# One decoder layer in float32 on eight cores: K pieces as native float32 products, a fixed work order per engine, and the splits taken off GpSimd

### What does this kernel compute?

```python
x = x + attn(layernorm(x))            # one head of 128: qkv = h @ Wqkv + bqkv; softmax(q k^T / sqrt(128)) v @ Wo + bo
h = layernorm(x)                      # cross-attention, 32 heads of 128, keys and values from ctx (128 x 512)
hn = rmsnorm(h) * ln_w
q, k, v = hn @ w_q.T, ctx @ w_k.T, ctx @ w_v.T              # each weight 4096 x 512
score = where(mask, einsum('qhd,khd->hqk', q, k) + position_bias, -inf)
x = x + h + (softmax(score) (masked to 0) applied to v).reshape(128, 4096) @ w_out.T
h = layernorm(x)                      # FFN: a base product and 8 LoRA experts, the best 2 weighted by a router
mid = einsum('sd,edr->ser', h, lora_A) * top2_weights(softmax(h @ router_W.T))
x = x + h @ base_W.T + 2 * einsum('ser,erd->sd', mid, lora_B)
```

### Which lines change?

- All eight K pieces are multiplied as they are loaded, as native float32 products of 128 x 128 x 128, 16 to a piece; the result is already transposed, so the K transposes go. K is neither cast nor subtracted. Q, V and O stay split in three passes.
- The own attention and the FFN are native float32 too. The FFN multiplies the unnormalised rows and corrects with column sums of its weights, which are formed ahead of the end.
- ScalarE makes all the high parts, VectorE all the low parts and the normalisation of the probabilities. GpSimd keeps the bias masks and small work.
- Each engine has its own written-out order. K0 is loaded and multiplied first. The raw pieces (overwritten by their low parts) have eight slots, the high parts five of their own; product banks are three and transposes share one.
- The given rows are spread over the partitions by one-row products, and the last O piece is computed in two column halves, each followed by its part of the residual and the transposes.

```diff
-PIECES = ([(k, g) for g in range(2) for k in "KV"]
...
+PIECES = [
+    ("K", 0), ("K", 1), ("V", 0), ("K", 2), ("V", 1), ("Q", 0), ("V", 2), ("K", 3), ("Q", 1), ("V", 3), ("O", 0),
+    ("K", 4), ("Q", 2), ("V", 4), ("O", 1), ("K", 5), ("Q", 3), ("V", 5), ("O", 2), ("K", 6), ("Q", 4), ("V", 6),
+    ("O", 3), ("K", 7), ("Q", 5), ("V", 7), ("Q", 6), ("Q", 7), ("O", 4), ("O", 5), ("O", 6), ("O", 7),
+]
...
-SLOTS = 6
-LEAD = 2
-FFN_FROM = 22
...
-HIGH_BY = shared_out(lambda i, h: "dve" if h == 1 and i and i % 4 == 0 else "act")
-LOW_BY = shared_out(lambda i, h: "pool" if (h == 1 and i % 4 and i < LAST) or (i, h) == (0, 0) else "dve")
...
+NATIVE = frozenset([("K", 0), ("K", 1), ("K", 2), ("K", 3), ("K", 4), ("K", 5), ("K", 6), ("K", 7)])
+SPLIT = [piece for piece in PIECES if piece not in NATIVE]
+RAW_RING = 8
+HIGH_RING = 5
+PRODUCT_RING = 3
...
+FFN_FROM = 25
...
+TENSOR_ORDER = [
+    ("warm_up", 6, False), ("given",), ("project", "K", 0, 0), ("warm_up", 5, True), ("own_rows",),
+    ("project", "K", 0, 1), ("own_qkv",), ("own_scores",), ("project", "K", 1, 0), ("own_turn",),
+    ("project", "K", 1, 1), ("own_weigh",), ("project", "V", 0, 0), ("own_out",), ("project", "V", 0, 1),
+    ("project", "V", 0, 2), ("project", "K", 2, 0), ("project", "K", 2, 1), ("cross_rows",), ("project", "V", 1, 0),
+    ("project", "V", 1, 1), ("project", "V", 1, 2), ("project", "Q", 0, 0), ("project", "Q", 0, 1),
+    ("project", "Q", 0, 2), ("project", "V", 2, 0), ("project", "V", 2, 1), ("turn", "Q", 0), ("project", "V", 2, 2),
...
+VECTOR_ORDER = [
+    ("ctx",), ("own_norm",), ("own_qkv",), ("own_scores",), ("own_turn",), ("low", 0, 0), ("low", 0, 1), ("own_out",),
+    ("mask",), ("cross_norm",), ("low", 1, 0), ("low", 1, 1), ("cross_rows",), ("low", 2, 0), ("low", 2, 1),
+    ("low", 3, 0), ("low", 3, 1), ("turn", "Q", 0), ("low", 4, 0), ("scores", 0), ("low", 4, 1), ("low", 5, 0),
...
+POOL_ORDER = [
+    ("constants",), ("own_norm",), ("biased",), ("cross_norm",), ("cross_rows",), ("bias_mask", 0), ("bias_mask", 1),
+    ("bias_mask", 2), ("bias_mask", 3), ("bias_mask", 4), ("bias_mask", 5), ("bias_mask", 6), ("bias_mask", 7),
+    ("ffn_sums",), ("ffn",),
+]
...
+        raw_at = [region(PIECE) for _ in range(RAW_RING)]
+        raw = [put(f"raw{i}", at, [P, PIECE]) for i, at in enumerate(raw_at)]
+        low_part = [put(f"low{i}", at, [P, PIECE], F32R) for i, at in enumerate(raw_at)]
+        high_part = [sb(f"high{i}", [P, PIECE], F32R) for i in range(HIGH_RING)]
...
+            sp.dma_start(given_row[:, :], given_rows[:, 2 * P:]).then_inc(given_loaded, 16)
+            sp.dma_start(ctx_raw[:, :], ctx_t).then_inc(ctx_loaded, 16)
+            sp.dma_start(raw[0][:, 0:HALF_PIECE], weights[0][:, 0:HALF_PIECE]).then_inc(first_half_loaded, 16)
             sp.dma_start(x_rows[:, :], x).then_inc(x_loaded, 16)
-            sp.dma_start(qkv_raw[:, :], w_qkv).then_inc(qkv_loaded, 16)
-            sp.dma_start(given[:, :], given_rows).then_inc(given_loaded, 16)
-            sp.dma_start(ctx_raw[:, :], ctx_t).then_inc(ctx_loaded, 16)
-            fetch(0)
-            sp.dma_start(wo_raw[:, :], w_o).then_inc(wo_loaded, 16)
...
-            def low(i, h):
-                by, count = LOW_BY[i, h]
-                if by == "pool":
-                    pool.wait_ge(hi_ready[HIGH_BY[i, h][0]], HIGH_BY[i, h][1])
-                    at, s = cols(h, HALF_PIECE), i % SLOTS
-                    pool.tensor_tensor(slot[s][1][:, at], slot_raw[s][:, at], slot[s][0][:, at].bitcast(F32),
-                                       ALU.subtract).then_inc(lo_ready["pool"], 1)
-            def ffn_split(n):
-                pool.wait_ge(ffn_hi_ready, n + 1)
-                at = slice(FFN_AT[n], FFN_AT[n + 1])
-                pool.tensor_tensor(ffn_s[1][:, at], ffn_raw[:, at], ffn_s[0][:, at].bitcast(F32),
-                                   ALU.subtract).then_inc(ffn_lo_ready, 1)
...
+            def given_spread():
+                pe.wait_ge(ones_ready, 1)
+                pe.wait_ge(given_loaded, 16)
+                for to, at in GIVEN_PARTS:
+                    ins = pe.matmul(to[:, 0:at.stop - at.start], ones[0:1, :], given_row[:, at], start=True, stop=True)
+                ins.then_inc(given_done, 1)
...
+                for part, to in enumerate((SCORES, WEIGHED)):
+                    for c in range(KC):
+                        ins = pe.matmul(to[:, 0:P], qkv_w[:, QKV * c + P * part:QKV * c + P * (part + 1)],
+                                        rows_t[:, cols(c)], start=c == 0, stop=c == KC - 1)
+                    ins.then_inc(own_qk_done, 1)
...
+            def native(kind, g, h):
+                i, n = POSITION[kind, g], PRODUCT[kind, g]
+                s, to = i % RAW_RING, PRODUCT_BANK[n % PRODUCT_RING]
+                if h == 0:
+                    after(pe, product_taken, n - PRODUCT_RING + 1)
+                    pe.wait_ge(ctx_loaded, 16)
+                    if i == 0:
+                        pe.wait_ge(first_half_loaded, 16)
+                if i or h:
+                    pe.wait_ge(raw_loaded[s], 16 * (i // RAW_RING + 1))
                 for c in range(2 * h, 2 * h + 2):
+                    for head in range(GROUP):
+                        ins = pe.matmul(to[:, cols(head)], raw[s][:, C * c + P * head:C * c + P * (head + 1)],
+                                        ctx_raw[:, cols(c)], start=c == 0 and head == 0,
+                                        stop=c == KC - 1, skip_group_check=True)
                 if h:
                     ins.then_inc(piece_done, 1)
+            def operands(kind, g):
+                if kind == "O":
+                    return OUT, ot[g % 2]
+                return PRODUCT_BANK[PRODUCT[kind, g] % PRODUCT_RING], cross_s if kind == "Q" else ctx_s
+            def split_piece(kind, g, part):
+                i, n = POSITION[kind, g], SPLIT_NO[kind, g]
+                to, lhs = operands(kind, g)
+                high, low = high_part[n % HIGH_RING], low_part[i % RAW_RING]
+                if part == 0:
+                    if kind == "O":
+                        pe.wait_ge(ot_lo_ready, g + 1)
+                    else:
+                        after(pe, product_taken, PRODUCT[kind, g] - PRODUCT_RING + 1)
+                        if kind == "Q":
+                            pe.wait_ge(cross_lo_ready, 1)
+                        else:
+                            pe.wait_ge(ctx_lo_ready, 1)
+                if part < 2:
+                    pe.wait_ge(hi_ready, 2 * n + part + 1)
+                    for c in range(2 * part, 2 * part + 2):
+                        first = c == 0 and (kind != "O" or g == 0)
+                        pe.matmul(to[:, :], lhs[0][:, cols(c)], high[:, cols(c, C)], start=first, stop=False,
+                                  skip_group_check=True)
+                        pe.matmul(to[:, :], lhs[1][:, cols(c)], high[:, cols(c, C)], start=False, stop=False,
+                                  skip_group_check=True)
+                    return
+                for c in range(KC):
+                    if c % 2 == 0:
+                        pe.wait_ge(lo_ready, 2 * n + c // 2 + 1)
+                    ins = pe.matmul(to[:, :], lhs[0][:, cols(c)], low[:, cols(c, C)], start=False,
+                                    stop=c == KC - 1 and kind != "O", skip_group_check=True)
+                ins.then_inc(piece_done, 1)
+            def project(kind, g, part):
+                (native if (kind, g) in NATIVE else split_piece)(kind, g, part)
...
+            def last():
+                g = GROUPS - 1
+                i, n = POSITION["O", g], SPLIT_NO["O", g]
+                lhs, high, low = ot[g % 2], high_part[n % HIGH_RING], low_part[i % RAW_RING]
+                pe.wait_ge(hi_ready, 2 * n + 2)
+                pe.wait_ge(lo_ready, 2 * n + 2)
+                pe.wait_ge(ot_lo_ready, g + 1)
+                pe.wait_ge(product_taken, len(PRODUCTS))
+                for half, to in enumerate(LAST_OUT):
+                    for c in range(KC):
+                        of = slice(C * c + C // 2 * half, C * c + C // 2 * (half + 1))
+                        pe.matmul(to[:, 0:C // 2], lhs[0][:, cols(c)], high[:, of], start=c == 0, stop=False,
+                                  skip_group_check=True)
+                        pe.matmul(to[:, 0:C // 2], lhs[1][:, cols(c)], high[:, of], start=False, stop=False,
+                                  skip_group_check=True)
+                        ins = pe.matmul(to[:, 0:C // 2], lhs[0][:, cols(c)], low[:, of], start=False,
+                                        stop=c == KC - 1, skip_group_check=True)
+                        if half and c == 2:
+                            turn_half(0)
+                    ins.then_inc(out_half_done, 1)
...
+            def ffn_ones():
+                pe.wait_ge(ffn_summed, 1)
+                pe.wait_ge(consts_ready, 1)
+                pe.wait_ge(product_taken, len(PRODUCTS))
```

(176 more changed lines are left out.)

546 lines of the change are left out of this document (235 added, 311 removed).

### What did one profiled run look like?

How to read it: one execution, slowest core, us unless ns; L and a number is a source line. 1 busy time by engine, 2 the same in 40 slices (tenths; PEclk the granted TensorE clock), 3 DMA queues, 4 the chain that set the end, 5 groups by cost and what they waited for, 6 DMA issues and landing times.

```text
span 173.0 us, 2105 instructions; the slowest of 8 cores (165.0 to 173.0 us)
## 1 busy us (share of the span) xinstructions
PE 146.5 (85%) x730; PEld 118.8 (69%) x730; DVE 134.7 (78%) x145; ACT 99.1 (57%) x181; POOL 102.2 (59%) x56
## 2 busy tenths in 40 slices
PE   5979699647899799639979984999799789999992
PEld 5954488434788598429858863798578668888971
DVE  1357859999999586996599978977985999793742
ACT  2354864482558559802974559358267963996110
POOL 2135547798652998890385759619916953209900
PEclk9999579987999999996999999699999999999999
DMA  6999999998807999999199879954999994000001
GB/s 159 248 303 326 309 326 352 311 332 315 227 15 161 258 309 320 349 339 350 44 294 224 261 271 243 301 237 99 240 294 333 320 347 193 0 0 4 0 0 61
DMA packets 7212, 39.23 MB, mean 227 GB/s; under 512 B 929, under 2 KB 1185, under 8 KB 2978
## 3 DMA queue, kind: packets, MB, share of 16 engines
q1 hardware_dynamic: 7202, 39.10, 73.1%
HBM read 38.84 MB, written 0.26 MB: 226 GB/s over the span
## 4 chain that ended last, share of the span: by engine, by line
PE 30%; DVE 27%; DMA 16%; issue 10%; ACT 9%; POOL 6%; SPq 1%; DVEq 0%; ACTq 0%
DMA w<-in_weights 16%; DVE w_lo L826 14%; PE bank L460 6%; PE bank L462 6%; PE bank L461 6%; ACT w_hi L664 5%; POOL w_lo L428 4%; DVE w_hi L819 4%; PE bank L574 4%; ACT probs L689 3%; PE bank L560 3%; POOL probs L447 2%; DVE hidden L748 2%; PE bank L503 1%; PE bank L466 1%
## 5 line engine op out<-in xcount | busy, mean ns | idle before, releaser
L826 DVE TENSOR_TENSOR w_lo<-w,w_hi 128x1024 fp32r<-128x1024 f32 x43 | 76.3, 1786 | 9.5 <-ACT w_hi L664 9.2
L428 POOL TENSOR_TENSOR w_lo<-w,w_hi 128x1024 fp32r<-128x1024 f32 x21 | 59.5, 2842 | 23.9 <-ACT w_hi L664 23.8
L664 ACT CAST w_hi<-w 128x1024 fp32r<-128x1024 f32 x57 | 58.5, 1049 | 10.8 <-DMA w<-in_weights 10.8
L460 PE MATMUL bank<-w_hi,ctx_hi 128*128 128x512 f32 x64 | 28.2, 441 | 10.0 <-POOL w_lo L428 5.7
L447 POOL TENSOR_TENSOR probs<-probs,inv 128x512 f32<-128x512 f32 x8 | 14.2, 1776 | 21.1 <-DVE inv L855 21.1
L462 PE MATMUL bank<-w_hi,ctx_lo 128*128 128x512 f32 x64 | 26.5, 415 | 0.0
L461 PE MATMUL bank<-w_lo,ctx_hi 128*128 128x512 f32 x64 | 26.2, 409 | 0.0
L460 PEld LDWEIGHTS bank<-w_hi,ctx_hi 128*128 128x128 f32 x64 | 12.9, 201 | 14.4 <-issue 10.5
L683 ACT COPY taken<-bank 128x512 f32<-128x512 f32 x16 | 9.3, 584 | 13.6 <-PE bank L462 13.6
L460 PE MATMUL bank<-w_hi,cross_t_hi 128*128 128x512 f32 x32 | 13.9, 434 | 2.4 <-DVE cross_t_lo L757 2.4
L689 ACT ACTIVATE probs<-probs,neg_max 128x128 f32<-128x128 f32 x32 | 12.5, 394 | 5.1 <-DVE neg_max L849 5.1
(11 more groups left out here) (143 smaller groups left out, 230.3 us busy)
## 6 DMA issues: line engine op xcount, KB each, us to landing
w<-in_weights SPq DMA_DIRECT2D x32, 1024.0 KB, 11.5
bias<-in_pos_bias SPq DMA_DIRECT2D x8, 256.0 KB, 5.9
ffn<-in_w_base SPq DMA_DIRECT2D x1, 1024.0 KB, 8.2
qkv<-in_w_qkv SPq DMA_DIRECT2D x1, 768.0 KB, 6.6
ffn<-in_w_routed SPq DMA_DIRECT2D x1, 272.0 KB, 11.9
x_rows<-in_x SPq DMA_DIRECT2D x1, 256.0 KB, 2.7
ctx<-in_ctx_t SPq DMA_DIRECT2D x1, 256.0 KB, 6.6
wo<-in_w_o SPq DMA_DIRECT2D x1, 256.0 KB, 10.2
```

What stands on the lines that cost most here:

```text
L428: pool.tensor_tensor(slot[s][1][:, at], slot_raw[s][:, at], slot[s][0][:, at].bitcast(F32), ALU.subtract).then_inc(lo_ready["pool"], 1)
L460: pe.matmul(to, lhs[0], rhs[0], start=start, stop=False, skip_group_check=True)
L664: act.copy(slot[s][0][:, at], slot_raw[s][:, at]).then_inc(hi_ready["act"], 1)
L826: dve.tensor_tensor(slot[s][1][:, at], slot_raw[s][:, at], slot[s][0][:, at].bitcast(F32), ALU.subtract).then_inc(lo_ready["dve"], 1)
```

### What were the times without the change?

| | before |
|---|---|
| median of 3 runs | 175.01 us (174.05 to 175.1) |
| the profiled execution | span 173.0 us, slowest of 8 cores (165.0 to 173.0) |
| TensorE matmul busy | 146.5 us (85%) |
| VectorE busy | 134.7 us (78%) |
| GpSimd busy | 102.2 us (59%) |
| ScalarE busy | 99.1 us (57%) |
| DMA | 39.23 MB, mean 227 GB/s over the span; most slices of the span that are not starved run at 300 to 350 GB/s |
| chain that ended last | TensorE 30%, VectorE 27%, DMA 16%, issue 10%, ScalarE 9%, GpSimd 6% |
| mean granted TensorE clock of the profiled core | 0.951 |

### What was predicted before the run?

TensorE was taken to bound the kernel after: 135 us at full clock, plus 4 before the first product, about 6 for clock and 6 of waits, a 151 us span; with 1.5 to 2 us more, 153 us, range 145 to 163.

### What happened to the run time?

Faster: a run takes 9.2% less time than it did.

The kernel after takes 157.61 us (median of 4 runs, 156.72 to 157.96) against 175.06 us before (4 runs): a ratio of 0.908, 95% interval 0.898 to 0.917, a gain of 17.5 us. The profiled execution took 156.72 us; its slowest core has a span of 154.9 us, at a mean granted clock of 0.978. A difference from the 157.61 us of the kernel after is one between sessions, between which the kernel before moved by up to 0.9 us.

A forecast was written before the change was run, and what follows sets the result against it.

The forecast's parts named there:

- What bounds the kernel before: Middle of the kernel before: no single engine bounds; waits pass between engines, low parts the weak link, VectorE median 2.53 us.
- That a late low holds a slot and so starves the loads: Kernel before: a late low holds a slot, the next load starts late, and one weight load takes 13.78 us of chain.
- That a quarter fewer highs and lows is part of the gain: Splits of the pieces: the change takes away a quarter of all highs and lows, leaving VectorE 48 lows, 58 us.
- VectorE 100 us, ScalarE 90 us, loads 119 us: Kernel after: estimated work of VectorE and ScalarE, and 39 MB of loads at some 330 GB/s; none of these should bound.
- The sum of TensorE: Kernel after: TensorE bounds, with 95 us of pieces, about 22 of attention, 9 of own attention, 9 of FFN and tail.
- The earlier start and the shorter tail as gains: Both ends of the kernel: an earlier first product and shorter tail, with waits between 20 and 140 us, gain some 22 us.
- The rival, a clock at half for a quarter of the work: Fixed orders cause head-of-line waits each group; half-clock products add about 30 us: 181 us; chance of slower 0.03.

### Why was the prediction right, and where it was off?

The main cause of the 17.5 us is the new sharing of the splits, above all that GpSimd no longer forms low parts. With the sharing alone changed in the kernel before (all highs on ScalarE, all lows on VectorE), the time fell from 174.1 to 161.1 us, 13.1 us of the gain. That change also took seven highs, 13.2 us busy, off VectorE, and their part in the 13.1 us was not measured apart; lows alone, 15 of 48 given back to GpSimd in the kernel after, cost 5.3 us. The mechanism is that GpSimd's work slows VectorE's: with all lows left on VectorE and GpSimd given 15 subtractions of its own that nothing reads, the kernel after went from 157.6 to 170.9 us, and a VectorE low from 1.31 to 1.68 us. Nothing waits for those subtractions except GpSimd's own later work, and VectorE waited for GpSimd no longer than without them (1.4 us).

- **What bounds the kernel before.** The forecast said that each piece passes from engine to engine and that the slow lows on both engines were the weak link. Right. Between the first Q and the last O product the kernel before took 123.3 us for about 101 us of TensorE steps, the kernel after 112.8 us for as many. TensorE's recorded waits for lows were 5.7 us for GpSimd's and 4.2 us for VectorE's in the kernel before, 1.3 us with the sharing alone changed and 1.4 us after.
- **That a late low holds a slot and so starves the loads.** The first half fits the runs; the cost isn't shown. With the unread subtractions on GpSimd the DMA share of the kernel after fell to 0.73 and 0.62 between 80 and 120 us, with the slots unchanged (1.00 and 0.96 without them); with the sharing alone changed in the kernel before it rose there from 0.74 and 0.75 to 0.99 and 0.90. But an earlier gap, near 44 to 52 us (DMA share in tenths 3 and 4), stayed in that run, and the time was 161.1 us all the same. With six slots instead of eight the kernel after took 157.4 us, the same. No run gave the kernel before more slots, so what its starved loads cost beside the lows' direct delay of the products stays open. The 13.78 us of the one load in its chain are no measure of it: the median from issue to landing is 11.5 us there, of which one load of 1.05 MB by itself takes 3.2 us at 330 GB/s, an estimate; the rest is spent among the loads issued before it.
- **That a quarter fewer highs and lows is part of the gain.** Not as a net part here. The kernel before with the sharing alone changed, and all 32 pieces still split, has a middle of 112.1 us, as short as that of the whole change (112.8 us). Within the new fixed orders it does count: with five K pieces split again the kernel took 168.1 us, up to 10.5 us more. The split K needs transposes, a shared bank and 14.6 us of VectorE there; native K buys what the new orders need, without a shorter middle than the old list has with its splits on the right engines.
- **VectorE 100 us, ScalarE 90 us, loads 119 us.** Measured: 105.7 us and 88.5 us busy, and loads that ran at 308 to 347 GB/s between 10 and 120 us and ended near 121.5 us. A low took 1.306 us on average instead of 1.2 (median 1.218, longest 2.321), probably since GpSimd keeps the bias masks and the residual, which read SBUF beside them; 48 x 0.106 us is 5.1 of the 5.7 us that VectorE was above the estimate. That none of the three bounds fits the runs: weight loads make up 22% of the chain that ended last in the kernel after, but 5% with six slots at the same time, and TensorE itself waited for one only once, for 1.0 us.
- **The sum of TensorE.** Native K at 3.6 us a piece: measured, 1.79 us for half a piece in the chain after. The middle was put at 100.5 us of steps plus 12 us for clock and waits, and took 112.8: TensorE's recorded waits there are 7.2 us, and the clock took some 1.8 us by its windows, an estimate. The start, put at 4 + 9 us and 16.3 us for five pieces, 29.3 us in all, took 32.2. The miss lies ahead of the first K product, which began at 7.9 us instead of 4, after a wait of 1.0 us for its load; from there TensorE ran without a recorded wait to the first Q product at 32.27 us, 24.4 us for the 25.3 of the forecast. The tail was put at 9 us and took 9.9. These two are the terms that were too small: 3.8 us together, about the distance between the forecast span of 151 us and the measured 154.9 us. The time, 157.6 us instead of 153, lies inside the range.

```profile
7.92 3.36 PE L445 MATMUL bank<-ctx_raw,raw 128*128 128x128 f32 x16 [1.01 <-DMA raw<-in_weights]
...
32.27 0.47 PE L474 MATMUL bank<-high,cross_hi 128*128 128x512 f32 x1
```

- **The earlier start and the shorter tail as gains.** Right in kind. Against the kernel before with the sharing alone changed (161.1 us), the rest of the change gives 3.5 us. The spans differ by 4.3 us: 2.8 us at the start and 2.2 us in the tail are won, 0.7 us in the middle is lost.
- **The rival, a clock at half for a quarter of the work.** It didn't come. In the trace after, the granted clock is 0.57 from 8 to 12 us, behind TensorE's 1.0 us wait for the first K load, and 1.00 in every stretch between 20 and 100 us. It is 0.91 from 100 to 120 us, where products stepped by 0.43 us instead of 0.23, at half the clock, for some 3.5 us. In that stretch VectorE had stood 7.4 us at the sum of the FFN's weights, whose last load, issued at 102.84 us, it must await in its fixed order; TensorE then waited 2.1 us for VectorE's copy of a transposed Q, and behind that wait came the slow products. This is the head-of-line wait that the rival named, met once and not in every group.

```profile
102.84 8.79 DMA ffn_w<-in_w_lora_b
111.75 0.45 DVE sums_sb L823
...
112.44 0.69 DVE qt L788
113.18 1.20 PE bank L531 x8
...
115.24 0.43 PE bank L474
...
118.22 0.89 PE bank L545 x8
```

The lines above are of the chain that ended last in the kernel after (start, us, what). VectorE's wait at the weight sum and the half-speed products are on the path to the end.

### What carries over to other kernels?

Don't count a helper's work as free because its engine has idle time: where VectorE's instruction reads two SBUF operands, GpSimd's instructions that read SBUF beside it were paid for in VectorE's time here, so compare VectorE's busy time with and without the helper. 15 of 48 halves moved to GpSimd left VectorE as busy as before (106.5 against 105.7 us). Before redesigning the order of work, try the share of engines by itself: two lines gave 13.1 of 17.5 us here, and the new kernel with 18 of 58 lows on GpSimd and five K pieces split took 174.3 us, no less than the old one. A gap in the loads shows that something is late, and is no measure of the time that it costs: change the number of slots alone, in the kernel that has the gap.

### What did the runs show of the hardware that I had not expected?

- Unrelated GpSimd work of 33.4 us lengthened VectorE's lows by 17.9 us in all (61.3 to 79.2), its busy time by 20.8 us and the run by 13.3 us, though VectorE was idle for 49 us of the span without it. Most of what VectorE lost was passed on to the end.
- GpSimd pays as well: its mask over 128 x 512 took 1.74 us on average in the kernel after, and 2.08 us in the run with its own extra subtractions.
- The number of loads in flight can fall from about 5.5 to 4 (17.1 and 12.6 us from issue to landing, at one load of 1.05 MB each 3.1 us or so, an estimate) with no change in the rate or in the time.
